# One float32 tile of attention probabilities in place of 16-bit high and low parts

## The chip, the cores and the metric

The kernel runs on one core of a Trainium2 chip. The metric is the device time of one execution in microseconds (us). TensorE is called PE here, VectorE DVE, ScalarE ACT, GpSimd POOL, as in the profile.

## What is computed

Two layers over x of 8 batches, 128 tokens and 128 channels: a cross-attention block with three routed experts (layer 0), and a block of self-attention, cross-attention and an MLP with modulated norms (layer 1). The change lies in the two attentions of layer 1, each with 16 heads of width 8:

```python
x_norm = modulate(_ln(x), shift_a, scale_a)
q, k, v = jnp.split(x_norm @ W_qkv + b_qkv, 3, axis=-1)
...
attn_w = jax.nn.softmax(jnp.einsum('bhqd,bhkd->bhqk', q, k) * scale, axis=-1)
attn_out = jnp.einsum('bhqk,bhkd->bhqd', attn_w, v)
...
c_attn_w = jax.nn.softmax(jnp.einsum('bhqd,bhsd->bhqs', q_c, k_c) * scale, axis=-1)
c_attn_out = jnp.einsum('bhqs,bhsd->bhqd', c_attn_w, v_c)
```

All inputs and the output are float32.

## The kernel before

Everything stays in SBUF; ten loads bring inputs and weights, three stores bring the result out. The order of the work is written out by hand: the lists START, ITEM, SIDE_WORK and END (L58 to L130) are joined by schedule() into one list of steps, and each engine runs those of the steps that it has a part in, in that order. A step's name on PE is the matmul (mix), and with _out it is what an engine does with the result (mix_out). Semaphores order the engines among each other; each PSUM bank is claimed by PE once its last reader has counted up (claim, L351).

Layer 1's attention is a loop over 16 items: item i is batch i % 8 of the self-attention (i below 8) or of the cross-attention. One item has these steps.

- scores, four chunks of four heads (L593): PE multiplies queries with block-diagonal keys that DMAs lay out; VectorE reduces each chunk to the negated maximum of every row (L911), the guard.
- guard and guard_t: VectorE splits the guard into two bf16 parts (L920, L921), PE transposes them (L601), VectorE copies that out (L928).
- probs1, four chunks: PE makes the transposed scores (L614) and adds the guard by four more matmuls (L617), in PSUM banks 3 and 4 by turns. ScalarE takes the exponential of a chunk twice, into the float32 ring pf (L1103) and into the 16-bit tile ph (L1106). GpSimd subtracts the two and writes the low part pl in 16 bits (L1192).
- mix: for each head PE multiplies ph (L633) and pl (L634), as stationary operands, with the head's values. These are 25 columns in bf16: high, middle and low part of eight values, and a one for the row sum. So a mix is 32 matmuls in bank 5.
- mix_out: VectorE takes the reciprocal of the sums (L940), adds the three parts (L941) and multiplies (L944).

The values come from a projection of four batches at a time (values, L574). VectorE writes the high part (L902) and the remainder vrest (L903), and GpSimd makes the middle and low parts of it (L1184, L1185).

ITEM weaves the items: while the probs chunks of item i run, PE also does the scores of item i + 1, and between probs chunk 2 and chunk 3 the mix of item i - 1. The mix is followed by probs chunk 3 and the transposition of the next guard; on VectorE, mix_out stands between the guard's split and the copy of its transpose. SIDE_WORK puts the rest of layer 0 and the projections of layer 1 into gaps of the items: transpositions (L374), projections (L550, L652), selector matmuls that spread heads into slots (L558, L560), norms (L765). Items 3, 7, 11 and 13, counted by the mix that ends them, have none between two mixes.

Of the kernel before, what the change touches and what calls it, by code (L numbers as in the profile page):

```python
# [13 lines left out]
P = 128  # L14
NB = 8
# [7 lines left out]
NC = 4  # L23
HC = NH // NC
NM = 4
VW = 3 * D + 1
NI = 2 * NB
NR = 2
PR = 3
EPS0 = 1e-5  # L30
EPS1 = 1e-6
SCALE0 = float(P) ** -0.5
# [132 lines left out]
def pixart_block(nc, x, ctx, ctx_turned, first, hidden_w, second, layer1, late, bias_rows, out):  # L165
    steps = schedule()

    with ExitStack() as stack:
        def sb(name, shape, dt=F32):
            return stack.enter_context(nc.sbuf_tensor(name, shape, dt))  # L170
# [74 lines left out]
        low = sb("low", [P, 2, HN], F32R)  # L245

        diag = sb("diag", [P, NR, 2, HC, NC, P], F32R)
        vals = sb("vals", [P, 2, NB, NH, VW], BF16)
        vrest = sb("vrest", [P, HN])
        slots = sb("slots", [P, NB, 2, NC, P], F32R)  # L250
        slots_k, slots_q = slots[:, :, 0], slots[:, :, 1]

# [16 lines left out]
        def part(at, n):  # L269
            return arena1[:, at:at + n]  # L270
# [3 lines left out]
        p0 = part(3072, 1024).rearrange("p (b n) -> p b n", b=NB)  # L274
        p0_t = part(4096, 1024).rearrange("p (b n) -> p b n", b=NB)

        pf = part(0, PR * HN).rearrange("p (r n) -> p r n", r=PR)
        ph = part(1536, 2048).bitcast(F16).rearrange("p (r c n) -> p r c n", r=2, c=NC)
        pl = part(3584, 2048).bitcast(F16).rearrange("p (r c n) -> p r c n", r=2, c=NC)
        attn = part(5632, 1024).rearrange("p (b n) -> p b n", b=NB)  # L280
        attn_t = part(6656, 512)
        y_t = part(7168, 512)
# [5 lines left out]
            "x_in0", "x_in1", "ctx_in", "ctx_turned_in", "first_in", "hidden_w_in", "second_in", "layer1_in",  # L288
            "late_in", "rows_in", "out_done",

            "pool", "ident_made", "pair_sel_made", "diag_zero", "rstd_made", "rows_split", "values_low", "p_low",

            "hat_t_made", "kq_w_made", "anchor_made", "mod_made", "kq_made",
            "v0_made", "s0_made", "p0_t_made", "ev_made", "gate1_made", "hidden_made", "router_made", "probs_t_made",
# [4 lines left out]
            "vec", "vec_const", "cols_ready", "kq_w_ready", "abias_ready", "mod_ready", "moments_ready", "hat_ready",  # L299
            "kq_ready", "s0_max", "p0_ready", "ev_ready", "router_ready",  # L300
            "probs_centered", "router_p_ready", "gate_ready", "routed_ready", "delta_t_ready", "res_ready",
            "low_ready", "slots_first", "values_rest", "guard_ready", "guard_t_ready", "scores_read", "mix_read",
            "attn_ready", "y_ready",

            "head_sel_ready", "silu_c_ready", "hat_t_ready", "v0_ready", "s0_exp", "p0_t_ready", "gate_h_ready",
            "hidden_ready", "probs_exp", "gate_tanh", "routed_t_ready", "high_ready", "slots_rest",
            "p_high", "attn_t_ready", "mlp1_ready")}
        diag_in = [sem(f"diag_in{r}") for r in range(NR)]
        diag_k_in = sem("diag_k_in")

# [35 lines left out]
        def _(pe):  # L346
# [21 lines left out]
            def free():  # L368
                return side or ALL
# [193 lines left out]
            def values_(n):  # L563
                a, g = VALUES[n]
                if a:
                    normed("c", g)
                else:
                    normed("1", g)
                src, w = ((norm_t, wqkv1[:, 2, :]), (ctx_hat_t, wkvc[:, 1, :]))[a]
                if n == 0:  # L570
                    pe.wait_ge(S["layer1_in"], 16)
                o = claim(("values", n), "values_rest", n + 1, free())
                for j in range(HB):
                    last = pe.matmul(o[:, j * P:(j + 1) * P], tok(src, g * HB + j), w, start=True, stop=True)  # L574
                last.then_inc(S["values_made"], 1)
# [28 lines left out]
            def probs1_(i, c):  # L604

                b = i % NB
                if c == 0:
                    pe.wait_ge(diag_in[i % NR], 16 * HC * (i // NR + 1))
                    pe.wait_ge(S["guard_t_ready"], i + 1)
                    if i == 0:  # L610
                        pe.wait_ge(S["head_sel_ready"], 1)
                bank = [3, 4][(i * NC + c) % 2]
                o = claim(("probs1", i, c), "p_high", i * NC + c + 1, [bank])
                pe.matmul(o, slots_k[:, b, c, :], diag[:, i % NR, 0, :, c, :],  # L614
                          start=True, stop=False)
                for j in range(HC):
                    last = pe.matmul(o[:, j * P:(j + 1) * P], head_sel[:, c * HC + j, :], guard_t[:, i % 2, :],  # L617
                                     start=False, stop=(j == HC - 1))
                last.then_inc(S["scores_t_made"], 1)
                if (i, c) == (NI - 1, NC - 1):  # L620
                    side.extend([3, 4])

            def mix_(i):
                a, b = divmod(i, NB)
                if b % HB == 0:
                    pe.wait_ge(S["values_low"], VALUES.index((a, b // HB)) + 1)
                pe.wait_ge(S["p_high"], NC * (i + 1))
                pe.wait_ge(S["p_low"], NC * (i + 1))
                o = claim(("mix", i), "mix_read", i + 1, [5])
                for h in range(NH):  # L630
                    c, j = divmod(h, HC)
                    at = o[:, h * VW:(h + 1) * VW]
                    pe.matmul(at, ph[:, i % 2, c, j * P:(j + 1) * P], vals[:, a, b, h, :], start=True, stop=False)  # L633
                    last = pe.matmul(at, pl[:, i % 2, c, j * P:(j + 1) * P], vals[:, a, b, h, :],  # L634
                                     start=False, stop=True)
                last.then_inc(S["mix_made"], 1)
                if i == NI - 1:
                    side.append(5)
# [69 lines left out]
        def _(dve):  # L708
# [8 lines left out]
            def bank(key):  # L717
                return banks[:, bank_of[key], :]
# [4 lines left out]
            dve.memset(vals[:, :, :, :, 3 * D:VW].rearrange("p a b h o -> p (a b h o)"), 1.0)  # L723
# [171 lines left out]
            def values_(n):  # L895
                a, g = VALUES[n]
                dve.wait_ge(S["values_made"], n + 1)
                if n:
                    dve.wait_ge(S["values_low"], n)
                o = bank(("values", n)).rearrange("p (x d) -> p x d", d=D)  # L900
                v = vals[:, a, g * HB:(g + 1) * HB].rearrange("p b h w -> p (b h) w")
                link(dve.tensor_copy(v[:, :, 0:D], o))  # L902
                dve.tensor_tensor(vrest[:, :].rearrange("p (x d) -> p x d", d=D), o, v[:, :, 0:D], ALU.subtract)\  # L903
                    .then_inc(S["values_rest"], 1)

            def scores_(i, c):
                n = i * NC + c
# [23 lines left out]
            def mix_(i):  # L931
                dve.wait_ge(S["mix_made"], i + 1)
                b = i % NB
                if i >= NB and i % HB == 0:
                    dve.wait_ge(S["attn_t_made"], i // HB - 1)
                if i:
                    dve.wait_ge(S["attn_ready"], i)
                o = bank(("mix", i))[:, 0:NH * VW].rearrange("p (h w) -> p h w", w=VW)
                t = attn[:, b, :].rearrange("p (h d) -> p h d", d=D)
                dve.reciprocal(rden[:], o[:, :, 3 * D])  # L940
                dve.tensor_reduce(t, o[:, :, 0:3 * D].rearrange("p h (s d) -> p h d s", s=3), AX_X, ALU.add)\  # L941
                    .then_inc(S["mix_read"], 1)
                dve.wait_ge(S["mix_read"], i + 1)
                dve.tensor_tensor(t, t, rden[:, :].unsqueeze(2).to_broadcast([P, NH, D]), ALU.mult)\  # L944
                    .then_inc(S["attn_ready"], 1)

            def gated(out, o, bias, which, b0, nb):
# [43 lines left out]
        def _(act):  # L991
# [103 lines left out]
            def probs1_(i, c):  # L1095

                n = i * NC + c
                if n == 0:
                    act.wait_ge(S["ev_made"], NHALF)
                act.wait_ge(S["scores_t_made"], n + 1)  # L1100
                if n >= PR:
                    act.wait_ge(S["p_low"], n - PR + 1)
                act.activation(pf[:, n % PR, :], bank(("probs1", i, c)), ACT.Exp, scale=SCALE1)  # L1103
                if i >= 2 and c == 0:
                    act.wait_ge(S["mix_made"], i - 1)
                act.activation(ph[:, i % 2, c, :], bank(("probs1", i, c)), ACT.Exp, scale=SCALE1)\  # L1106
                    .then_inc(S["p_high"], 1)

            def attn_t_(p):
                act.wait_ge(S["attn_t_made"], p + 1)  # L1110
# [23 lines left out]
        def _(pool):  # L1134
# [43 lines left out]
            def values_(n):  # L1178

                a, g = VALUES[n]  # L1180
                v = vals[:, a, g * HB:(g + 1) * HB].rearrange("p b h w -> p (b h) w")
                r = vrest[:, :].rearrange("p (x d) -> p x d", d=D)
                pool.wait_ge(S["values_rest"], n + 1)
                link(pool.tensor_copy(v[:, :, D:2 * D], r))  # L1184
                pool.tensor_tensor(v[:, :, 2 * D:3 * D], r, v[:, :, D:2 * D], ALU.subtract)\  # L1185
                    .then_inc(S["values_low"], 1)

            def probs1_(i, c):

                n = i * NC + c  # L1190
                pool.wait_ge(S["p_high"], n + 1)
                pool.tensor_tensor(pl[:, i % 2, c, :], pf[:, n % PR, :], ph[:, i % 2, c, :], ALU.subtract)\  # L1192
                    .then_inc(S["p_low"], 1)

            mine = {"stats": stats_, "anchor_out": anchor_, "split": split_, "values_out": values_,
                    "probs1_out": probs1_}
            for st in steps:
                if st[0] in mine:
                    mine[st[0]](*st[1:])
# [102 lines left out]
```

## Time and profile before

| | us |
|---|---|
| median of two runs | 241.94 |
| the two runs | 240.21, 243.66 |
| the profiled execution, as timed | 239.12 |
| its span, first to last instruction | 237.3 |

The profile is of one execution. A time in its rows is counted from the span's start. A matmul that the program issues in float32 stands in the trace as two loads of weights (PEld) and two matmuls; a busy matmul lasts until its result is out, so that matmuls in a row overlap, and their cost to each other is the distance of their starts.

### The profile page before, as it was taken

To read this page: it belongs to the slowest core of one execution; us is meant where nothing else is said; L and a number is where in the kernel's file an instruction comes from. 1 tells how busy PE (TensorE), PEld (TensorE's weight loads), DVE (VectorE), ACT (ScalarE), POOL (GpSimd) and SP (SyncE) were. 2 spreads that over 40 slices of the span, in tenths; PEclk is the share of its full clock that TensorE was granted. 3 is DMA by queue.
4 is the path that set the end of the run, shared out by engine and by line. 5 is a ranking of instruction groups with operands and counts; after the bars stand their busy time and mean duration, and the time that the engine had idled before them with its cause. 6 is when DMAs were issued, how large, how long until landed. Compare 5 with 4: busy or idle time off the path is not lost.

```text
span 237.3 us, 4248 instructions
## 1 busy us (share of the span) xinstructions
PE 195.6 (82%) x1457; PEld 126.1 (53%) x1457; DVE 165.6 (70%) x389; ACT 137.2 (58%) x290; POOL 107.3 (45%) x111
## 2 busy tenths in 40 slices
PE   1709999998999899748778888879969988869995
PEld 0306855595445587425345555555635656655583
DVE  6892579096514598986469895899897898973432
ACT  5003628833586634655447766786648776768551
POOL 1690039033200054762038672577565487876200
PEclk9999999999999999997999999999999999979999
DMA  6980000000001522300045302043421343100002
GB/s 188 411 310 0 0 4 0 1 0 3 0 0 36 122 66 50 84 1 3 0 110 114 90 13 56 22 93 90 91 55 33 88 93 91 44 4 0 0 3 88
DMA packets 7269, 14.59 MB, mean 61 GB/s; under 512 B 1488, under 2 KB 1872, under 8 KB 7120
## 3 DMA queue, kind: packets, MB, share of 16 engines
q1 hardware_dynamic: 7248, 14.32, 22.0%
q8 instruction: 12, 0.20, 0.3%
q14 instruction: 9, 0.07, 0.1%
HBM read 5.40 MB, written 0.52 MB: 25 GB/s over the span
## 4 chain that ended last, share of the span: by engine, by line
PE 46%; DVE 33%; issue 9%; DMA 5%; SPq 3%; ACT 2%; POOL 1%; DVEq 0%; ACTq 0%
DVE hat L765 8%; DVE guard L911 7%; PE banks L374 5%; PE banks L449 4%; PE banks L450 4%; PE banks L558 3%; PE banks L684 3%; PE banks L593 3%; PE banks L675 3%; DVE bn L751 3%; DMA diag<-slots 2%; DMA res<-in_x_dram 2%; PE banks L614 2%; PE banks L514 2%; PE banks L550 2%
## 5 line engine op out<-in xcount | busy, mean ns | idle before, releaser
L1192 POOL TENSOR_TENSOR arena<-arena 128x512 f16<-128x512 f32 x64 | 73.2, 1167 | 38.0 <-ACT arena L1106 38.0
L1103 ACT ACTIVATE arena<-banks 128x512 f32<-128x512 f32 x64 | 38.7, 605 | 23.6 <-PE banks L617 23.5
L911 DVE TENSOR_REDUCE guard<-banks 128x4 f32<-128x512 f32 x64 | 41.1, 682 | 8.2 <-PE banks L593 7.8
L1106 ACT ACTIVATE arena<-banks 128x512 f16<-128x512 f32 x64 | 38.8, 607 | 0.0
L614 PE MATMUL banks<-diag,slots 128*128 128x512 f32 x64 | 30.1, 470 | 2.5 <-issue 1.6
L593 PE MATMUL banks<-diag,slots 128*128 128x512 f32 x64 | 28.4, 480 | 2.9 <-DMA diag<-slots 1.1
L617 PE MATMUL banks<-guard_t,head_sel 128*128 128x128 bf16 x256 | 26.2, 227 | 0.0
L617 PEld LDWEIGHTS banks<-guard_t,head_sel 128*128 128x128 bf16 x256 | 14.9, 100 | 14.4 <-issue 12.5
L1184 POOL CAST vals<-vrest 128x512 bf16<-128x512 f32 x4 | 2.8, 703 | 43.5 <-DVE vrest L903 43.5
L765 DVE TENSOR_SCALAR hat<-res,moments,rstd 128x128 f32<-128x128 f32 x32 | 19.4, 866 | 3.5 <-POOL rstd L1159 3.5
L1092 ACT CAST slots<-banks 128x512 fp32r<-128x512 f32 x24 | 13.5, 591 | 12.4 <-PE banks L560 12.2
L1038 ACT ACTIVATE arena<-banks,abias 128x128 f32<-128x128 f32 x56 | 15.7, 375 | 5.1 <-PE banks L450 4.8
L558 PE MATMUL banks<-high,slot_sel 128*128 128x512 f32 x32 | 14.6, 457 | 4.2 <-DVE low L881 1.2
L1157 POOL TENSOR_SCALAR var_eps<-moments 128x4 f32<-128x4 f32 (+1 forms) x11 | 2.5, 229 | 34.4 <-DVE moments L754 34.2
L374 PE MATMUL banks<-ident,hat 128*128 128x128 f32 x40 | 7.8, 324 | 11.9 <-DVE hat L765 11.9
L614 PEld LDWEIGHTS banks<-diag,slots 128*128 128x128 f32 x64 | 12.4, 194 | 7.7 <-issue 3.9
L633 PE MATMUL banks<-vals,arena 128*128 128x25 bf16 x256 | 15.1, 175 | 0.3 <-issue 0.3
L633 PEld LDWEIGHTS banks<-vals,arena 128*128 128x128 f16 x256 | 14.2, 96 | 1.6 <-issue 1.4
L634 PE MATMUL banks<-vals,arena 128*128 128x25 bf16 x256 | 15.0, 174 | 0.0
L593 PEld LDWEIGHTS banks<-diag,slots 128*128 128x128 f32 x64 | 11.2, 189 | 6.0 <-DMA diag<-slots 1.4
L374 PEld LDWEIGHTS banks<-ident,hat 128*128 128x128 f32 x40 | 5.5, 166 | 16.0 <-DVE hat L765 15.3
L634 PEld LDWEIGHTS banks<-vals,arena 128*128 128x128 f16 x256 | 13.8, 97 | 0.1
(146 smaller groups left out, 393.4 us busy)
## 6 DMA issues: line engine op xcount, KB each, us to landing
diag<-slots SPq DMA_DIRECT2D x48, 128.0 KB, 2.4
diag<-slots SPq DMA_DIRECT2D x32, 64.0 KB, 2.0
hidden_sb<-in_hidden_w_dram SPq DMA_DIRECT2D x1, 1348.5 KB, 8.4
layer_sb<-in_layer_dram SPq DMA_DIRECT2D x1, 768.0 KB, 10.6
late_sb<-in_late_dram SPq DMA_DIRECT2D x1, 640.0 KB, 12.2
res<-in_x_dram SPq DMA_DIRECT2D x2, 256.0 KB, 4.3
arena<-in_ctx_turned_dram SPq DMA_DIRECT2D x1, 512.0 KB, 5.2
ctx_tok<-in_ctx_dram SPq DMA_DIRECT2D x1, 512.0 KB, 9.2
```

The source lines that it names most:

```text
L374: last = pe.transpose(o[:, j * P:(j + 1) * P], src[:, b0 + j, :], ident[:, :])
L558: pe.matmul(o, slot_sel[:, k, c].rearrange("p j s d -> p (j s d)"), high[:, n % 2, :], start=True, stop=False)
L593: pe.matmul(o, slots_q[:, b, c, :], diag[:, (i - 1) % NR, 1, :, c, :], start=True, stop=True).then_inc(S["scores_made"], 1)
L614: pe.matmul(o, slots_k[:, b, c, :], diag[:, i % NR, 0, :, c, :], start=True, stop=False)
L617: last = pe.matmul(o[:, j * P:(j + 1) * P], head_sel[:, c * HC + j, :], guard_t[:, i % 2, :], start=False, stop=(j == HC - 1))
L633: pe.matmul(at, ph[:, i % 2, c, j * P:(j + 1) * P], vals[:, a, b, h, :], start=True, stop=False)
L634: last = pe.matmul(at, pl[:, i % 2, c, j * P:(j + 1) * P], vals[:, a, b, h, :], start=False, stop=True)
L765: last = dve.tensor_scalar(hat[:, k % 2, j, :], t[:, b0 + j, :], moments[:, n, j, 0:1], rstd[:, n, j:j + 1], ALU.subtract, ALU.mult)
L911: dve.tensor_reduce(guard[:, i % 2, c * HC:(c + 1) * HC], by_batch(bank(("scores", i, c))), AX_X, ALU.max, negate=True).then_inc(S["scores ...
L1103: act.activation(pf[:, n % PR, :], bank(("probs1", i, c)), ACT.Exp, scale=SCALE1)
L1106: act.activation(ph[:, i % 2, c, :], bank(("probs1", i, c)), ACT.Exp, scale=SCALE1)\
L1192: pool.tensor_tensor(pl[:, i % 2, c, :], pf[:, n % PR, :], ph[:, i % 2, c, :], ALU.subtract)\
```

## The change

ScalarE takes one exponential a chunk, into one float32 tile of two items, and GpSimd's subtraction goes. The values are stored in float32 as eight columns and a one, so that VectorE's remainder and GpSimd's two instructions per projection go as well. Each head of a mix is one float32 matmul with nine moving columns. VectorE's part of the mix is the reciprocal and one product that reads PSUM. Semaphores are renamed and dropped accordingly; the lists of steps stay as they are.

```diff
-VW = 3 * D + 1
+VW = D + 1
...
-        vals = sb("vals", [P, 2, NB, NH, VW], BF16)
-        vrest = sb("vrest", [P, HN])
+        vals = sb("vals", [P, 2, NB, NH, VW])
...
-        pf = part(0, PR * HN).rearrange("p (r n) -> p r n", r=PR)
-        ph = part(1536, 2048).bitcast(F16).rearrange("p (r c n) -> p r c n", r=2, c=NC)
-        pl = part(3584, 2048).bitcast(F16).rearrange("p (r c n) -> p r c n", r=2, c=NC)
+        probs = part(0, 2 * NC * HN).rearrange("p (r c n) -> p r c n", r=2, c=NC)
...
-                    pe.wait_ge(S["values_low"], VALUES.index((a, b // HB)) + 1)
-                pe.wait_ge(S["p_high"], NC * (i + 1))
-                pe.wait_ge(S["p_low"], NC * (i + 1))
-                o = claim(("mix", i), "mix_read", i + 1, [5])
+                    pe.wait_ge(S["values_ready"], VALUES.index((a, b // HB)) + 1)
+                pe.wait_ge(S["probs_ready"], NC * (i + 1))
+                o = claim(("mix", i), "attn_ready", i + 1, [5])
                 for h in range(NH):
                     c, j = divmod(h, HC)
-                    at = o[:, h * VW:(h + 1) * VW]
-                    pe.matmul(at, ph[:, i % 2, c, j * P:(j + 1) * P], vals[:, a, b, h, :], start=True, stop=False)
-                    last = pe.matmul(at, pl[:, i % 2, c, j * P:(j + 1) * P], vals[:, a, b, h, :],
-                                     start=False, stop=True)
+                    last = pe.matmul(o[:, h * VW:(h + 1) * VW], probs[:, i % 2, c, j * P:(j + 1) * P],
+                                     vals[:, a, b, h, :], start=True, stop=True)
...
-                link(dve.tensor_copy(v[:, :, 0:D], o))
-                dve.tensor_tensor(vrest[:, :].rearrange("p (x d) -> p x d", d=D), o, v[:, :, 0:D], ALU.subtract)\
-                    .then_inc(S["values_rest"], 1)
+                dve.tensor_copy(v[:, :, 0:D], bank(("values", n)).rearrange("p (x d) -> p x d", d=D))\
+                    .then_inc(S["values_ready"], 1)
...
-                dve.reciprocal(rden[:], o[:, :, 3 * D])
-                dve.tensor_reduce(t, o[:, :, 0:3 * D].rearrange("p h (s d) -> p h d s", s=3), AX_X, ALU.add)\
-                    .then_inc(S["mix_read"], 1)
-                dve.wait_ge(S["mix_read"], i + 1)
-                dve.tensor_tensor(t, t, rden[:, :].unsqueeze(2).to_broadcast([P, NH, D]), ALU.mult)\
+                link(dve.reciprocal(rden[:], o[:, :, D]))
+                dve.tensor_tensor(attn[:, b, :].rearrange("p (h d) -> p h d", d=D), o[:, :, 0:D],
+                                  rden[:, :].unsqueeze(2).to_broadcast([P, NH, D]), ALU.mult)\
                     .then_inc(S["attn_ready"], 1)
...
-                if n >= PR:
-                    act.wait_ge(S["p_low"], n - PR + 1)
-                act.activation(pf[:, n % PR, :], bank(("probs1", i, c)), ACT.Exp, scale=SCALE1)
                 if i >= 2 and c == 0:
                     act.wait_ge(S["mix_made"], i - 1)
-                act.activation(ph[:, i % 2, c, :], bank(("probs1", i, c)), ACT.Exp, scale=SCALE1)\
-                    .then_inc(S["p_high"], 1)
+                act.activation(probs[:, i % 2, c, :], bank(("probs1", i, c)), ACT.Exp, scale=SCALE1)\
+                    .then_inc(S["probs_ready"], 1)
...
-            def probs1_(i, c):
-
-                n = i * NC + c
-                pool.wait_ge(S["p_high"], n + 1)
-                pool.tensor_tensor(pl[:, i % 2, c, :], pf[:, n % PR, :], ph[:, i % 2, c, :], ALU.subtract)\
-                    .then_inc(S["p_low"], 1)
```

On PE, around the mix of an item of the middle of the loop, the order before is this (diag and slots are the operands of the scores, arena the tile that holds the probabilities, vals the values):

```order
L593 MATMUL banks<-diag,slots 128x512
L614 MATMUL banks<-diag,slots 128x512
L617 MATMUL banks<-guard_t,head_sel 128x128 x4
L633 MATMUL banks<-vals,arena 128x25
L634 MATMUL banks<-vals,arena 128x25
```

and after the change it is this:

```order
L589 MATMUL banks<-diag,slots 128x512
L610 MATMUL banks<-diag,slots 128x512
L613 MATMUL banks<-guard_t,head_sel 128x128 x4
L627 MATMUL banks<-vals,arena 128x9 x16
L610 MATMUL banks<-diag,slots 128x512
L613 MATMUL banks<-guard_t,head_sel 128x128 x4
```

The pair L633 and L634, sixteen times over, is one matmul per head now; chunks, mix and the chunk behind the mix keep their places.

On VectorE, one item of the middle of the loop before, from the reduction of the scores to the copy of the guard's transpose:

```order
L911 TENSOR_REDUCE guard<-banks 128x4 x4
L920 CAST guard_pair<-guard 128x16
L921 TENSOR_TENSOR guard_pair<-guard,guard_pair 128x16
L940 RECIPROCAL rden<-banks 128x16
L941 TENSOR_REDUCE arena<-banks 128x128
L944 TENSOR_TENSOR arena<-arena,rden 128x128
L928 COPY guard_t<-banks 128x128
```

and after:

```order
L900 TENSOR_REDUCE guard<-banks 128x4 x4
L909 CAST guard_pair<-guard 128x16
L910 TENSOR_TENSOR guard_pair<-guard,guard_pair 128x16
L928 RECIPROCAL rden<-banks 128x16
L929 TENSOR_TENSOR arena<-banks,rden 128x128
L917 COPY guard_t<-banks 128x128
```

The sum over three parts is gone, and the copy of the guard's transpose still stands behind the mix's instructions.

## Rows read from the trace of the kernel before

**Rows 1.** The page, part 1: busy us, share of the span, instructions

```profile
PE 195.6 (82%) x1457; PEld 126.1 (53%) x1457; DVE 165.6 (70%) x389; ACT 137.2 (58%) x290; POOL 107.3 (45%) x111
```

**Rows 2.** The page, part 4: the chain that ended last, by engine

```profile
PE 46%; DVE 33%; issue 9%; DMA 5%; SPq 3%; ACT 2%; POOL 1%; DVEq 0%; ACTq 0%
```

**Rows 3.** The page, part 5: the largest group (busy us, mean ns, idle before, releaser)

```profile
L1192 POOL TENSOR_TENSOR arena<-arena 128x512 f16<-128x512 f32 x64 | 73.2, 1167 | 38.0 <-ACT arena L1106 38.0
```

**Rows 4.** Stretches of the loop and the tail, busy us and granted clock

```profile
95.80:125.00 29.20, 20.95 (x156) 12.02 (x154) 20.25 (x41) 15.22 (x31) 12.32 (x13) 0.94 0.15 37
125.00:163.28 38.28, 31.61 (x323) 20.00 (x320) 32.58 (x69) 26.70 (x51) 24.14 (x23) 1.00 0.31 72
163.28:194.76 31.48, 26.86 (x266) 17.20 (x263) 27.36 (x59) 22.12 (x43) 19.60 (x19) 1.00 0.29 68
194.76:206.84 12.08, 10.42 (x130) 7.49 (x128) 11.20 (x29) 9.00 (x18) 9.88 (x11) 1.00 0.28 67
206.84:219.41 12.57, 10.48 (x111) 6.98 (x108) 7.31 (x20) 9.81 (x20) 9.09 (x10) 0.86 0.01 2
219.41:237.30 17.89, 14.85 (x93) 10.39 (x93) 6.30 (x18) 7.48 (x17) 1.87 (x4) 1.00 0.09 30
```

**Rows 5.** Timeline of PE: float32 passes with eight columns; the last mix, L633

```profile
26.05 1.42 PEld L393 LDWEIGHTS banks<-first_sb,hidden_sb 128*128 128x128 f32 x12
...
219.41 0.17 PE L633 MATMUL banks<-vals,arena 128*128 128x25 bf16 x1 [0.29 <-issue]
...
220.17 0.17 PE L633 MATMUL banks<-vals,arena 128*128 128x25 bf16 x1
```

**Rows 6.** Timeline: spacing without waits, and the clean item from mix 10 to 11

```profile
154.20 0.22 PE L601 MATMUL banks<-ident_h,guard_pair 128*128 128x128 bf16 x1 [0.35 <-ACT slots L1092]
...
154.97 0.39 PE L614 MATMUL banks<-diag,slots 128*128 128x512 f32 x1
...
155.72 0.40 PE L614 MATMUL banks<-diag,slots 128*128 128x512 f32 x1
...
189.07 0.18 PE L633 MATMUL banks<-vals,arena 128*128 128x25 bf16 x1
...
189.88 0.48 PE L614 MATMUL banks<-diag,slots 128*128 128x512 f32 x1
...
190.88 0.23 PE L601 MATMUL banks<-ident_h,guard_pair 128*128 128x128 bf16 x1 [0.28 <-DVE guard_pair L921]
...
191.98 0.21 DVE L928 COPY guard_t<-banks 128x128 bf16<-128x128 bf16 x1
...
192.29 0.48 PE L614 MATMUL banks<-diag,slots 128*128 128x512 f32 x1 [0.25 <-issue]
...
194.18 0.19 PEld L614 LDWEIGHTS banks<-diag,slots 128*128 128x128 f32 x1 [0.44 <-ACT arena L1106]
```

**Rows 7.** Side passes: the chain from 58 us, and selector pairs in the timeline

```profile
58.12 0.86 PE banks L449 x2
...
59.84 0.44 PE banks L374 x4
...
171.94 0.48 PE L558 MATMUL banks<-high,slot_sel 128*128 128x512 f32 x1
...
172.49 0.40 PE L558 MATMUL banks<-high,slot_sel 128*128 128x512 f32 x1
```

**Rows 8.** VectorE lines: duration ns min/median/max; three norms in the timeline

```profile
L903 DVE TENSOR_TENSOR vrest<-banks,vals x4: 691/692/692, 47.9 to 121.0; 128x512 f32<-128x512 f32 x4
...
L921 DVE TENSOR_TENSOR guard_pair<-guard,guard_pair x16: 174/1076/1112, 82.5 to 208.0; 128x16 bf16<-128x16 f32 x16
...
L765 DVE TENSOR_SCALAR hat<-res,moments,rstd x32: 312/340/6811, 9.0 to 226.0; 128x128 f32<-128x128 f32 x32
...
104.21 3.39 DVE L765 TENSOR_SCALAR hat<-res,moments,rstd 128x128 f32<-128x128 f32 x3 [0.90 <-POOL rstd L1159]
```

**Rows 9.** Timeline: the last transposition of the attention, behind the last mix

```profile
221.46 0.44 PE L374 MATMUL banks<-ident,arena 128*128 128x128 f32 x2
```

More of the change, by code:

```diff
@@ L25 @@
 NM = 4
-VW = 3 * D + 1
+VW = D + 1
 NI = 2 * NB
 NR = 2
-PR = 3
 EPS0 = 1e-5
@@ L289, in pixart_block @@
             "late_in", "rows_in", "out_done",
-            "pool", "ident_made", "pair_sel_made", "diag_zero", "rstd_made", "rows_split", "values_low", "p_low",
+            "pool", "ident_made", "pair_sel_made", "diag_zero", "rstd_made", "rows_split",
             "hat_t_made", "kq_w_made", "anchor_made", "mod_made", "kq_made",
@@ L301, in pixart_block @@
             "probs_centered", "router_p_ready", "gate_ready", "routed_ready", "delta_t_ready", "res_ready",
-            "low_ready", "slots_first", "values_rest", "guard_ready", "guard_t_ready", "scores_read", "mix_read",
+            "low_ready", "slots_first", "values_ready", "guard_ready", "guard_t_ready", "scores_read",
             "attn_ready", "y_ready",
@@ L306, in pixart_block @@
             "hidden_ready", "probs_exp", "gate_tanh", "routed_t_ready", "high_ready", "slots_rest",
-            "p_high", "attn_t_ready", "mlp1_ready")}
+            "probs_ready", "attn_t_ready", "mlp1_ready")}
         diag_in = [sem(f"diag_in{r}") for r in range(NR)]
@@ L571, in values_ @@
                     pe.wait_ge(S["layer1_in"], 16)
-                o = claim(("values", n), "values_rest", n + 1, free())
+                o = claim(("values", n), "values_ready", n + 1, free())
                 for j in range(HB):
@@ L612, in probs1_ @@
                 bank = [3, 4][(i * NC + c) % 2]
-                o = claim(("probs1", i, c), "p_high", i * NC + c + 1, [bank])
+                o = claim(("probs1", i, c), "probs_ready", i * NC + c + 1, [bank])
                 pe.matmul(o, slots_k[:, b, c, :], diag[:, i % NR, 0, :, c, :],
@@ L722, in _ @@
             dve.memset(guard_pair[:], 0.0)
-            dve.memset(vals[:, :, :, :, 3 * D:VW].rearrange("p a b h o -> p (a b h o)"), 1.0)
+            dve.memset(vals[:, :, :, :, D:VW].rearrange("p a b h o -> p (a b h o)"), 1.0)
             dve.wait_ge(S["ident_made"], 1)
@@ L897, in values_ @@
                 dve.wait_ge(S["values_made"], n + 1)
-                if n:
-                    dve.wait_ge(S["values_low"], n)
-                o = bank(("values", n)).rearrange("p (x d) -> p x d", d=D)
                 v = vals[:, a, g * HB:(g + 1) * HB].rearrange("p b h w -> p (b h) w")
-                link(dve.tensor_copy(v[:, :, 0:D], o))
-                dve.tensor_tensor(vrest[:, :].rearrange("p (x d) -> p x d", d=D), o, v[:, :, 0:D], ALU.subtract)\
-                    .then_inc(S["values_rest"], 1)
+                dve.tensor_copy(v[:, :, 0:D], bank(("values", n)).rearrange("p (x d) -> p x d", d=D))\
+                    .then_inc(S["values_ready"], 1)
             def scores_(i, c):
@@ L938, in mix_ @@
                 o = bank(("mix", i))[:, 0:NH * VW].rearrange("p (h w) -> p h w", w=VW)
-                t = attn[:, b, :].rearrange("p (h d) -> p h d", d=D)
-                dve.reciprocal(rden[:], o[:, :, 3 * D])
-                dve.tensor_reduce(t, o[:, :, 0:3 * D].rearrange("p h (s d) -> p h d s", s=3), AX_X, ALU.add)\
-                    .then_inc(S["mix_read"], 1)
-                dve.wait_ge(S["mix_read"], i + 1)
-                dve.tensor_tensor(t, t, rden[:, :].unsqueeze(2).to_broadcast([P, NH, D]), ALU.mult)\
+                link(dve.reciprocal(rden[:], o[:, :, D]))
+                dve.tensor_tensor(attn[:, b, :].rearrange("p (h d) -> p h d", d=D), o[:, :, 0:D],
+                                  rden[:, :].unsqueeze(2).to_broadcast([P, NH, D]), ALU.mult)\
                     .then_inc(S["attn_ready"], 1)
@@ L1176, in split_ @@
                 pool.memset(share[:], 1.0 / 32).then_inc(S["rows_split"], 1)
[L1178 to L1186, printed above, removed]
-            def probs1_(i, c):
-                n = i * NC + c
-                pool.wait_ge(S["p_high"], n + 1)
-                pool.tensor_tensor(pl[:, i % 2, c, :], pf[:, n % PR, :], ph[:, i % 2, c, :], ALU.subtract)\
-                    .then_inc(S["p_low"], 1)
-            mine = {"stats": stats_, "anchor_out": anchor_, "split": split_, "values_out": values_,
-                    "probs1_out": probs1_}
+            mine = {"stats": stats_, "anchor_out": anchor_, "split": split_}
             for st in steps:
```

## The prediction

> **What bounds the kernel now.** I read four things, in this order. First the page's busy shares: TensorE's matmuls are busy for 195.6 us of the 237.3 us span, and VectorE, ScalarE and GpSimd follow with 165.6, 137.2 and 107.3 us [rows 1]. Second the chain that ended last: PE 46%, DVE 33%, ACT 2%, POOL 1% [rows 2]. The reader is to see that the two engines that the change relieves most, POOL and ACT, hardly stand on that chain: the biggest group of the page, 64 subtractions on POOL (73.2 us) [rows 3], is work beside the path. Third, the stretches of the attention loop, cut where mixes 0, 2, 7, 11, 13 and 15 begin [rows 4]. From mix 0 to mix 15 (95.8 to 219.4 us) PE is busy for 100.3 of 123.6 us, so there is room on PE, but not much, and the clock is full in three of the five. Fourth, one item without side work from its mix to the next, 189.07 to 194.76 us [rows 6]: 5.69 us, in which PE runs its own passes and waits in three places: 1.00 us from probs chunk 3 to the guard's transposition (189.88 to 190.88), 1.41 us from there to the next probs chunk 0 (190.88 to 192.29, with the copy of the guard's transpose at 191.98, behind the mix's three instructions on VectorE), and before chunk 2 for a bank that the second exponential still reads (0.44 us in the row at 194.18).
>
> **The added price, on PE.** A mix is now 32 matmuls with 16-bit stationary operands. In the last mix the starts of the first and the sixteenth head stand at 219.41 and 220.17 [rows 5]: 0.76 us for 15 heads, 0.0507 per head, 0.0253 per matmul, 0.81 us per mix. The new mix is 16 float32 matmuls with nine moving columns. The nearest row is a float32 matmul with eight moving columns (L393): six matmuls of the program are 12 weight loads in the trace, two passes each, in 1.42 us; the last load lasts 0.19, so eleven steps take 1.23 us, 0.112 per pass [rows 5]. Sixteen heads are 32 passes, 32 x 0.112 = 3.58 us. The edit adds 3.58 - 0.81 = 2.77 us per mix, 16 x 2.77 = 44.3 us in all. That the width hardly matters is seen from its neighbours: four passes with 128 columns take 0.44 us, 0.11 each [rows 7]. From below the price is the 0.025 of the 16-bit passes, from above twice 0.112 for a mix that falls on the half clock. I take 0.112, a row of the same kind.
>
> **What hides of it.** I walk the clean item again with the new numbers, the mix starting at 0. Its passes end at 3.58. Probs chunk 3 behind it takes about 0.5 (a scores pass and a probs chunk together take 0.75, 154.97 to 155.72 [rows 6]; two thirds of it for the chunk is an estimate), so the guard's transposition starts at 4.1. Guard and its rest are ready by then, since VectorE computed them under the mix: of the 1.00 us from chunk 3 to the transposition, 0.5 was that wait, and it is gone. From the transposition to probs chunk 0 it is 0.77 where nothing else holds it (154.20 to 154.97 [rows 6]). VectorE's part of the mix is reciprocal and product alone, some 0.6 us behind the last result (3.8 to 4.4; an estimate: behind the last mix, with nothing beside it, the three instructions take about 1.0 [rows 5, 9], and the middle one goes), and the copy of the guard's transpose still fits behind it. Then 0.75 for chunk 0 with a scores pass, 0.75 for chunk 1 with the last one, without the bank wait since ScalarE reads each bank once, and 0.5 for chunk 2: 3.58 + 0.5 + 0.77 + 1.5 + 0.5 = 6.87 us against 5.69. So 1.6 of the 2.77 us hide and 1.18 stay.
>
> Items with side work carry its passes on PE. With the waits covered by the longer mix, such an item is 6.87 plus its side passes. These are 0.86 for a float32 projection of 512 columns, 0.44 for four transpositions and 0.51 for a selector pair (0.55 from 171.94 to 172.49, a little less in a run of them) [rows 7]. Items 4 and 8 carry two projections and two sets of transpositions, 2.6: 9.5 each. Items 5 and 9 carry six selector pairs, a projection and a transposition, 4.37, and keep some 0.9 of waits in the chain from the transposition over ScalarE's copy, the projection, the high and the low part to the selectors: 12.1 each. Items 6 and 10 carry two selector pairs: 7.9. Item 12 carries a set of transpositions and the output projection with its bias, 1.5: 8.4. Items 3, 7, 11 and 13 are clean. Item 14 has no scores passes left but 1.3 of transpositions and projection: 7.2. Item 15 is a mix, one chunk and three projections, 6.7.
>
> By the stretches of [rows 4]: mixes 2 to 7 go from 38.28 to 6.87 + 9.5 + 12.1 + 7.9 + 6.87 = 43.2, so +4.9. Mixes 7 to 11 go from 31.48 to 9.5 + 12.1 + 7.9 + 6.87 = 36.4, +4.9. Mixes 11 to 13 go from 12.08 to 15.3, +3.2. Mixes 13 to 15 go from 12.57 to 13.9, +1.3. In the tail the last transposition of the attention waits for the last mix and starts 2.05 us behind it (219.41 to 221.46 [rows 5, 9]). After, mix and one projection on PE make that 3.58 + 0.86 = 4.5, so +2.45: nothing hides there. Mixes 0 to 2 (29.2 us) hang on a chain over VectorE: 2 x 2.77 = 5.5 comes on, and some 5.3 goes off. That is three normalizations that take 3.39 us beside POOL's subtractions and 0.34 each in the median (2.4), one remainder of the values (0.7) [rows 8], two guard waits (1.0) and three bank waits (1.2): +0.2. Before the first mix one remainder of the values (0.7) goes from VectorE's path. The sum is 4.9 + 4.9 + 3.2 + 1.3 + 2.45 + 0.2 - 0.7 = 16.25 us.
>
> **What I cost at nothing.** The second exponential, one of ScalarE's two readings of each chunk, gives back only the bank wait counted above; PE's passes hide the rest. POOL's 64 subtractions are off the path. Their indirect cost is VectorE's: the guard's remainder (L921) lasts 0.174 us alone and 1.076 in the median, which is beside POOL [rows 8]. The Trainium skill (SBUF — State Buffer, "Who interferes with whom") says that a VectorE instruction with two SBUF inputs contends with a GpSimd instruction that reads SBUF, and this row agrees. By that rule alone 16 x 0.9 = 14.4 us would come back in the guard; in this walk it falls under the longer mix. If that cover were missing (a cheap mix), it would count 0.5 us an item. The copy of the values into float32 replaces one into 16 bits, with the same 512 elements from PSUM. The new product reads PSUM at one operand where the old one read SBUF; I take it as equal. The mix's bank is now free after the product and not after the sum, some 0.3 us later, with whole chunks to go before the next mix. The one exponential waits, as the second one did, for the mix two items back, which stands ahead of the chunk on PE. No DMA moves.
>
> **Against the runs.** The profiled execution took 239.12 us, span 237.3 and 1.8 around it. The sum gives 239.1 + 16.25 = 255.4, in round numbers 255. The two runs shown lie 1.1 and 4.5 us above that execution and their median 2.8 above it, so 255 is on the low side against the median; the range takes that in.
>
> **The rivals.**
>
> A, the other side, faster: float32 passes with so few columns run at the pace of the 16-bit ones. Then the mix stays at 0.81 us. Per item the guard's wait of 0.5 and the bank's 0.4 go and VectorE's part of the mix is about 0.3 shorter, 16 x 1.2 = 19, and with the 2.4 of the normalizations the time is about 218. It decides below 0.08 us per pass: my 16.25 us spread over 512 passes are 0.032 each, and 0.112 - 0.032 is no change. For it speaks that the chunks would then be free of both relieved engines; against it the L393 row, at 0.112. The Trainium skill (TensorE: Matmul & The Clock Gate, "Back-to-back issue gap") puts matmuls of 1 to 64 columns at an issue floor of about 25 ns, by which this rival would be the result; the L393 passes disagree with it. The same page ("Weight-path perf modes — Fast Weight Load (FWL) and DoubleRow") keeps its faster weight load from float32, which would explain the two rows.
>
> B, nearly everything hides: side-work items have more slack than I give them, and only the four clean items, item 15 (2.05) and the tail pay, 4 x 1.18 + 2.05 + 2.45 = 9.2, less 0.7 for the beginning: 247.6, with 246 as its lower end. For it speaks that PE idles 23 us from mix 0 to mix 15 by [rows 4]; against it, that many of these waits come after the mix in PE's order, where a longer mix covers nothing.
>
> C, less hides: the chains over VectorE and ScalarE behind each mix keep their waits (0.5 to 1 us an item), or the granted clock halves on mixes. It is 1.00 in most stretches and 0.86 in mixes 13 to 15 and 0.94 in mixes 0 to 2 [rows 4]: 0.06 x 29.2 x 2 = 3.5 us at the lower of its two levels, 1.2 against 2.4 GHz, which on a mix would cost 1.75 us. Ten items with 0.8 more and one or two such stretches make about 265.
>
> D, the two-pass form is not what the program gets for this shape (four loads a product): each mix another 3.58 us, 57 in all, over 310. The twelve loads for six matmuls speak against it.
>
> **How the numbers follow.** The forecast, 248 to 263, gets 0.77, A 0.03, B 0.08, C 0.11, D 0.01. About 2% can be told from no change. Below 237.1 lies A alone, 0.03; within 2%, up to 246.8, most of B, 0.07; the rest, 0.90, is slower. The range reaches to B's lower end and C's value, 246 to 266.
>
> **What would show it.** Right: 32 passes per mix at 0.112, first to last start 3.46 us; clean mixes 6.9 us apart; no wait of the guard's transposition for the guard's remainder, nor of a probs chunk for an exponential; the last transposition 4.5 us behind the last mix's first pass; guard remainders at 0.17 us; POOL down to some 30 us (107.3 - 73.2, and what it did for the values) and ScalarE's busy time well down, with no gain from either. Wrong: passes under 0.08; clean items below 6.2 or above 7.5 us; stretches 2 to 7 and 7 to 11 that grow by much less than 5 us each while the passes cost what I say (B), or by much more (C).

## The result, and the profile after

The changed kernel takes 284.08 us in the median of eleven runs (275.24 to 294.30), the kernel before 240.40 us (238.96 to 243.66, ten runs). The ratio, taken from the executions at the highest clock, is 1.1525, with a 95% interval of 1.1433 to 1.1617. The forecast was 255 us, 246 to 266: the direction was right, the size was not. The changed kernel's own runs spread by 7%, and the longer ones have, with small exceptions, the lower granted clock of TensorE: 275.24 us at a mean clock of 0.900, 294.30 us at 0.830. The profiled execution took 280.69 us, with a span of 278.5.

The page of the changed kernel, parts 1 and 2, and the chain of part 4, which answer to [rows 1, 2]:

```profile
PE 252.3 (91%) x1457; PEld 182.2 (65%) x1457; DVE 136.3 (49%) x369; ACT 109.3 (39%) x226; POOL 26.6 (10%) x39
...
PEclk9957999999999979799999977777979759975799
...
PE 79%; DVE 12%; DMA 3%; issue 2%; ACT 2%; SPq 1%; POOL 0%; DVEq 0%; ACTq 0%
```

The reader is to see three things. The work that the change removes is gone: POOL fell from 107.3 to 26.6 us, ACT from 137.2 to 109.3, VectorE from 165.6 to 136.3. PE rose from 195.6 to 252.3 us with as many instructions as before, and its share of the chain from 46% to 79%. And in the loop and the tail, the last 27 of the 40 slices, the row of the granted clock has eleven sevens and two fives.

The stretches between the same mixes as in [rows 4] (mixes 0, 2, 7, 11, 13, 15 and the end). A row has start and end, the length, the busy us of PE, PEld, DVE, ACT and POOL with their instructions, the granted clock (PEclk), the share of the DMA engines and their GB/s:

```profile
95.98:128.23 32.25, 27.48 (x156) 18.20 (x153) 14.34 (x38) 11.55 (x22) 1.25 (x2) 0.89 0.13 32
128.23:174.91 46.68, 45.63 (x323) 35.23 (x320) 24.88 (x64) 17.93 (x31) 1.26 (x2) 0.93 0.27 63
174.91:219.06 44.15, 43.34 (x265) 33.03 (x263) 20.96 (x55) 15.37 (x26) 1.29 (x2) 0.81 0.21 48
219.06:237.71 18.65, 18.40 (x131) 15.20 (x128) 8.38 (x27) 5.47 (x9) 1.26 (x2) 0.82 0.17 40
237.71:256.61 18.90, 18.85 (x110) 14.67 (x108) 4.68 (x18) 8.06 (x14) 0.94 (x2) 0.73 0.02 4
256.61:278.50 21.89, 18.99 (x94) 14.10 (x92) 5.88 (x17) 6.37 (x15) 0.94 (x2) 0.92 0.07 25
```

The shortfall of the clock times the stretch, doubled, is the time at the lower level of 1.2 GHz: 0.11 x 32.25 x 2 = 7.1 us in the first, and 50.8 us over the six. Before, it was 3.5 us in the first stretch and 3.5 in mixes 13 to 15 [rows 4]. Where these half-clock times lie is seen around mixes 8 and 9 (the same view of narrower stretches, and the timeline of PE):

```profile
184.70:191.50 6.80, 6.80 (x53) 5.63 (x53) 4.74 (x16) 1.79 (x3) 1.29 (x2) 1.00 0.01 2
191.50:194.90 3.40, 3.40 (x12) 2.31 (x11) 2.17 (x7) 1.19 (x2) 0.00 (x0) 0.50 0.00 0
194.90:205.20 10.30, 9.62 (x65) 7.32 (x65) 4.63 (x10) 4.59 (x8) 0.00 (x0) 1.00 0.20 51
205.20:208.60 3.40, 3.28 (x12) 2.10 (x11) 0.64 (x3) 1.77 (x3) 0.00 (x0) 0.50 0.02 5
```

```profile
187.56 3.69 PE L627 MATMUL banks<-vals,arena 128*128 128x9 f32 x32
...
201.40 3.63 PE L627 MATMUL banks<-vals,arena 128*128 128x9 f32 x32
...
205.66 0.63 PE L554 MATMUL banks<-high,slot_sel 128*128 128x512 f32 x1
...
206.08 0.63 PE L556 MATMUL banks<-low,slot_sel 128*128 128x512 f32 x1
...
206.51 0.63 PE L610 MATMUL banks<-diag,slots 128*128 128x512 f32 x1
...
209.52 0.40 PE L610 MATMUL banks<-diag,slots 128*128 128x512 f32 x1
```

A mix runs its 32 passes in 3.69 us at the full clock (187.56 to 191.25). Then, from 191.5 on, the clock is at half for 3.4 us; the same happens at 205.2 behind the mix of 201.40. What pays is what stands behind the mix: selector and probs passes start 0.42 us apart (205.66, 206.08, 206.51) and last 0.63, where the same pass lasts 0.40 at 209.52. PE does not idle ahead of these two falls; the engine is busy with the mix. So it is with the others: from mix 0 on the clock falls twelve times, and each time within 1.6 us of the start of a mix's last pass. Mixes 2, 3, 4 and 12 have no fall beside them.

### The profile page after: what moved, and what is told of

Same layout as the page of the kernel before. It is cut to its first block, busy times and chain, and to the rows that moved or that the text cites. A ratio compares the mean times of both kernels' runs of the same rounds, so it can differ in the third digit from the quotient of the medians.

```text
span 278.5 us, 4038 instructions
## 1 busy us (share of the span) xinstructions
PE 252.3 (91%) x1457; PEld 182.2 (65%) x1457; DVE 136.3 (49%) x369; ACT 109.3 (39%) x226; POOL 26.6 (10%) x39
## 4 chain that ended last, share of the span: by engine, by line
PE 79%; DVE 12%; DMA 3%; issue 2%; ACT 2%; SPq 1%; POOL 0%; DVEq 0%; ACTq 0%
PE banks L627 21%; PE banks L610 7%; PE banks L589 6%; PE banks L613 6%; DVE hat L758 5%; PE banks L370 5%; PE banks L510 4%; PE banks L668 4%; PE banks L546 3%; PE banks L445 3%; PE banks L446 3%; PE banks L554 3%; PE banks L677 3%; PE banks L556 2%; DMA res<-in_x_dram 2%
## 5 line engine op out<-in xcount | busy, mean ns | idle before, releaser
L627 PEld LDWEIGHTS banks<-vals,arena 128*128 128x128 f32 x512 | 60.8, 198 | 1.0 <-issue 0.8
L627 PE MATMUL banks<-vals,arena 128*128 128x9 f32 x512 | 60.9, 260 | 0.0
L589 PE MATMUL banks<-diag,slots 128*128 128x512 f32 x64 | 32.2, 543 | 1.7 <-DVE res L863 0.8
L610 PE MATMUL banks<-diag,slots 128*128 128x512 f32 x64 | 33.1, 517 | 0.0
L928 DVE RECIPROCAL rden<-banks 128x16 f32<-128x16 f32 x16 | 4.1, 257 | 52.5 <-PE banks L627 52.5
L758 DVE TENSOR_SCALAR hat<-res,moments,rstd 128x128 f32<-128x128 f32 x32 | 15.2, 737 | 3.5 <-POOL rstd L1142 3.5
L610 PEld LDWEIGHTS banks<-diag,slots 128*128 128x128 f32 x64 | 14.8, 232 | 3.1 <-issue 1.4
L589 PEld LDWEIGHTS banks<-diag,slots 128*128 128x128 f32 x64 | 13.0, 220 | 4.7 <-issue 1.8
L556 PE MATMUL banks<-low,slot_sel 128*128 128x512 f32 x32 | 14.2, 444 | 0.0
L445 PE MATMUL banks<-norm_t,hidden_sb 128*128 128x512 f32 (+1 forms) x24 | 12.3, 593 | 0.3 <-DVE arena L803 0.3
L554 PEld LDWEIGHTS banks<-high,slot_sel 128*128 128x128 f32 x32 | 6.8, 211 | 8.5 <-issue 7.8
L446 PE MATMUL banks<-arena,hidden_sb 128*128 128x512 f32 (+1 forms) x24 | 12.3, 592 | 0.0
```

Source lines behind the costliest of these rows:

```text
L445: pe.matmul(o, lhs(0), half(x_hat_t, g), start=True, stop=False)
L446: return pe.matmul(o, lhs(1), half(ev_t, g), start=False, stop=True)
L554: pe.matmul(o, slot_sel[:, k, c].rearrange("p j s d -> p (j s d)"), high[:, n % 2, :], start=True, stop=False)
L556: pe.matmul(o, slot_sel[:, k + 1, c].rearrange("p j s d -> p (j s d)"), low[:, n % 2, :], start=False, stop=True).then_inc(S["sel_made"], 1)
L589: pe.matmul(o, slots_q[:, b, c, :], diag[:, (i - 1) % NR, 1, :, c, :], start=True, stop=True).then_inc(S["scores_made"], 1)
L627: last = pe.matmul(o[:, h * VW:(h + 1) * VW], probs[:, i % 2, c, j * P:(j + 1) * P], vals[:, a, b, h, :], start=True, stop=True)
```

## The experiments

Three theories stood. G: prices and walk of the prediction are right, and the rest of the loss is the granted clock, which falls behind mixes because their passes stream nine columns only. L: the clock falls, but because of the float32 weight loads, whatever streams behind them. W: the waits behind the mix are longer than walked, and the clock falls because PE waits.

**128 moving columns.** Only the number of columns changes, and the place of some tiles, since a pad stands behind the values. If a pass is bound by its weight load, it should not get longer.

```diff
+MOVING = 128
...
-                    last = pe.matmul(o[:, h * VW:(h + 1) * VW], probs[:, i % 2, c, j * P:(j + 1) * P],
-                                     vals[:, a, b, h, :], start=True, stop=True)
+                    last = pe.matmul(o[:, h * VW:h * VW + MOVING], probs[:, i % 2, c, j * P:(j + 1) * P],
+                                     vals_flat[:, a, b, h * VW:h * VW + MOVING], start=True, stop=True)
```

> The changed kernel with 128 moving columns per head instead of 9: the further columns come from the values behind the head's own, later heads overwrite what they write, and the result is the same. Theory G (price and walk are right; the rest of the loss is TensorE's granted clock, which falls behind mixes because passes with nine columns leave the array almost nothing to do): a pass stays at 0.112 us, the half-clock stretches behind the mixes go, mean clock 0.97 or more, clean items 6.8 to 6.9 us, time 252 to 259 us. Rival L (the float32 weight loads bring the clock down, whatever columns follow): clock 0.83 to 0.90 as now, 275 to 292 us. Rival W (waits behind the mix are longer than walked, and the clock falls because TensorE waits): clock and time as now, 275 to 292 us.

It took 257.73 us in the median (257.47 to 258.97), ratio 1.076 (1.0706 to 1.0814), at a mean clock of 0.999 in the profiled execution. The same stretches of its span, and its row of the clock:

```profile
PEclk9999999999999999999999999999999999999999
```

```profile
95.46:124.44 28.98, 24.32 (x156) 16.50 (x153) 14.39 (x38) 11.56 (x22) 1.26 (x2) 1.00 0.16 36
124.44:168.62 44.18, 42.74 (x323) 33.38 (x320) 24.49 (x64) 17.73 (x31) 1.27 (x2) 1.00 0.27 60
168.62:206.08 37.46, 35.88 (x265) 28.11 (x263) 20.50 (x55) 14.90 (x27) 1.25 (x2) 1.00 0.26 57
206.08:221.52 15.44, 15.18 (x130) 12.87 (x128) 8.43 (x27) 5.41 (x10) 1.27 (x2) 1.00 0.31 67
221.52:235.46 13.94, 13.79 (x110) 11.44 (x108) 4.62 (x18) 7.19 (x13) 0.95 (x2) 1.00 0.03 6
235.46:255.74 20.28, 17.35 (x94) 13.05 (x92) 5.87 (x17) 7.14 (x17) 0.95 (x2) 0.98 0.08 27
```

From mix 0 to the end this is 160.28 us, the changed kernel's rows add up to 182.52: 22.2 us for 50.8 us at half clock, 0.44 us for each. This difference lies in the items in which the changed kernel's clock falls, and in no other. From mix 2 to mix 5 its clock is full, and these items take 29.15 us in both (the changed kernel first, then 128 columns):

```profile
128.23:157.38 29.15, 28.10 (x204) 21.34 (x202) 17.21 (x45) 11.99 (x21) 1.26 (x2) 1.00 0.27 63
```

```profile
124.44:153.59 29.15, 28.10 (x204) 21.33 (x202) 17.03 (x45) 12.01 (x21) 1.27 (x2) 1.00 0.29 63
```

With more columns on the same loads the falls are gone, so L and W fall as the cause of this part; G holds.

**32 moving columns.** The same edit with 32.

> The same with 32 moving columns. Theory G: a pass stays at 0.112 us; clock and time between the changed kernel's and those with 128 columns, 255 to 280 us. Rivals L and W: as the changed kernel, 275 to 292 us.

271.82 us in the median of four runs, 261.41 at a mean clock of 0.954 to 277.81 at 0.895. That is between the two, as G has it, though one run of the four lies in the rivals' range. In the profiled execution the clock is 0.90 over the 174.54 us from mix 0 to the end: some 35 us at half, against 50.8 with nine columns.

**The mix in four parts.** The passes stay, their neighbours change: four heads behind each probs chunk.

```diff
                 last.then_inc(S["scores_t_made"], 1)
+                if i:
+                    mix_part(i - 1, c)
```

> The changed kernel with the mix cut in four: four heads (eight passes, 0.9 us) behind each probs chunk of the next item, in place of all sixteen heads between chunks 2 and 3. The same passes in all. Theory G: no stretch of 3.5 us holds sparse passes alone, so the clock falls less often, mean 0.93 or more, and the time is 250 to 270 us. Rival L: the same number of loads, clock 0.83 to 0.90, 275 to 292 us. Rival W: the waits behind the mix move with its last part; 275 us or more.

270.09 us (266.09 to 275.21), ratio 1.1178 (1.1059 to 1.1298). The profiled execution's clock is 0.936:

```profile
PEclk9968999999999999999959999999999999657599
```

In the loop the clock falls at one place, and most of the rest is in the last items and the tail, where no scores passes stand between the parts. So the sparse stretch counts, not the number of loads: L falls here too. The time stays above that with 128 columns. Part of this is the falls that are left. The other part is longer items: a clean one, an item without side work, takes 7.13 us (161.63 to 168.76) against 6.75 with 128 columns. There VectorE's reciprocal and product wait for the mix's last part, and the copy of the guard's transpose stands behind them, so that the next probs chunk starts 1.00 us behind the transposition (167.22 to 168.22), against 0.58 with 128 columns (218.41 to 218.99).

**One float32r pass.** Probabilities and values are rounded to float32r; ten columns.

```diff
-        vals = sb("vals", [P, 2, NB, NH, VW])
+        vals = sb("vals", [P, 2, NB, NH, VW], F32R)
...
-        probs = part(0, 2 * NC * HN).rearrange("p (r c n) -> p r c n", r=2, c=NC)
+        probs = sb("probs", [P, 2, NC, HN], F32R)
```

> The changed kernel with probabilities and values rounded to float32r and ten moving columns: one pass per head instead of two (what a float32 product keeps beyond float32r is left out). The price theory: 16 passes at 0.112 are 1.8 us per mix, 1.0 above the kernel before and 1.8 below the changed one; clean items 6.87 - 1.79 = 5.1 us against 5.69 before. Theory G: sparse stretches are half as long, so few falls, clock 0.95 or more, 230 to 242 us. Rival L: half the loads, clock 0.91 to 0.95, 245 to 260 us. Rival W: waits come back behind the shorter mix, 245 to 260 us at a full clock.

235.76 us (231.55 to 238.25) where the kernel before took 239.50 beside it. What a float32 product keeps beyond float32r is left out. Sixteen passes last 1.67 us from the first start to the last, 0.111 each; the clean item from mix 2 to mix 3 takes 4.97 us against the 5.1 expected. A few falls are left, with a mean clock of 0.956 in the profiled execution.

**One float32r pass, 200 columns.** The head's columns are repeated by a zero step, so that no memory is needed.

```diff
+WIDE = 20
...
-                    last = pe.matmul(o[:, h * VW:(h + 1) * VW], probs[:, i % 2, c, j * P:(j + 1) * P],
-                                     vals[:, a, b, h, :], start=True, stop=True)
+                    last = pe.matmul(o[:, h * VW:(h + WIDE) * VW].rearrange("p (r w) -> p r w", w=VW),
+                                     probs[:, i % 2, c, j * P:(j + 1) * P],
+                                     vals[:, a, b, h, :].unsqueeze(1).to_broadcast([P, WIDE, VW]), start=True, stop=True)
```

> The one-pass kernel with float32r, with each head's ten moving columns repeated 20 times by a zero step: 200 columns in a pass, later heads overwrite the surplus. Theory G: a pass stays near 0.112 us, no half-clock stretch behind mixes, and the falls that are left in the one-pass kernel (5 stretches, some 20 us at half clock, up to 1.7 us each) go: 226 to 232 us, faster than the kernel before by 3 to 5%. Rival L: clock and time as the one-pass kernel, 231 to 238 us. A rival on the pass: 200 columns make it longer than 0.112 us, up to 0.17, and the mix 2.7 us: 240 us or more.

229.90 us (228.07 to 230.49), ratio 0.9617 (0.9587 to 0.9647): faster than the kernel before. Its slowest run is 1.06 us below the fastest with ten columns (231.55). From mix 0 to the end its profiled execution is 6.0 us shorter than that with ten columns, and 5.9 of them lie in four items in which the clock fell there (behind mixes 3, 6, 8 and 10). Its passes last 0.115 us, and the loop and the tail have no half-clock stretch:

```profile
PEclk9985999999999999999999999999999999999999
```

**GpSimd's subtractions put back.** The 128-column kernel, with POOL subtracting each chunk from itself into a tile that nothing reads.

> The changed kernel with 128 moving columns and GpSimd's 64 subtractions put back, as work that nothing reads. The prediction held that under the longer mix GpSimd's work costs at most the three normalizations it slows (2.4 us), since VectorE's guard is covered: the time of the padded kernel (257.5 us) plus 0 to 4 us. Rival: the relief of VectorE from GpSimd is a large part of what hid the mix; then plus 8 us or more.

261.00 us (260.29 to 261.96), 3.3 us above the kernel without them: inside the 0 to 4 us. The four norms of mixes 0 to 1 show part of it, first without, then with POOL's work (timeline of both kernels):

```profile
105.70 1.12 DVE L763 TENSOR_SCALAR hat<-res,moments,rstd 128x128 f32<-128x128 f32 x4 [0.89 <-POOL rstd L1147]
```

```profile
105.57 2.55 DVE L764 TENSOR_SCALAR hat<-res,moments,rstd 128x128 f32<-128x128 f32 x4 [0.91 <-POOL rstd L1150]
```

That is 1.4 us. About as much again is the granted clock: PE waits longer for these norms (busy 0.72 of the 3.40 us from 104.60), and from 108.0 on the clock is at half for 3.4 us, which does not happen in the run without POOL's work; from the transposition behind the norms to mix 2 it is 19.08 us against 17.57. The clean items do not change (6.73 us from mix 2 to mix 3, 6.74 without). So 64 subtractions on POOL [rows 3] are worth about 3 us under the long mix, half of it, in the profiled execution, by way of the clock.

**The relief alone.** The kernel before with one exponential and no subtraction; both passes take the high part, and the low part of the probabilities is left out.

```diff
-                    last = pe.matmul(at, pl[:, i % 2, c, j * P:(j + 1) * P], vals[:, a, b, h, :],
+                    last = pe.matmul(at, ph[:, i % 2, c, j * P:(j + 1) * P], vals[:, a, b, h, :],
                                      start=False, stop=True)
```

> The kernel before without its second exponential and GpSimd's 64 subtractions: both passes of a head take the 16-bit high part, so the low part of the probabilities is left out (numerator and sum are doubled alike). PE keeps its 32 short passes per mix. This is what the change gives back where the mix does not get longer. By the walk the guard's wait (0.5) and the bank's (0.4) go in each item and 2.4 us of normalizations: 16 x 0.9 + 2.4 = 16.8 us, so about 223 us. Rival: the relief lies off the path, as the shares of the chain (ACT 2%, POOL 1%) suggest: 235 us or more.

223.10 us (221.41 to 224.74), ratio 0.9298 (0.927 to 0.9326). The walk's 223 is met, in part by luck. The clean item from mix 2 to mix 3 shrinks from 5.69 to 4.29 us, 1.4 where the walk had 0.9, and mix 0 starts 1.7 us earlier (94.14 after 95.81). Against that, two items in which the clock falls get longer (mix 6 to 7 from 5.94 to 7.54 us, mix 10 to 11 from 5.69 to 6.78). With the short mix the removed work is worth 16 us. With the long one only POOL's part was put back, and it is worth about 3; the second exponential was not.

**High part, one pass.** As the last, with the second pass gone as well.

> The kernel before without the low part of the probabilities, and without its second pass: one exponential a chunk into 16 bits, 16 passes of 25 columns per mix. Left out: the low part of the probabilities. Price theory: a mix is 16 x 0.025 = 0.4 us instead of 0.8. Where PE bounds the item (clean items of 4.3 us in the run with both passes) that is 0.4 us an item: 223.1 - 16 x 0.4 = 216.7, so 215 to 219 us. Rival: VectorE bounds the item by now and PE's saving is lost: 221 us or more.

222.27 us (221.24 to 224.31), ratio 0.9291 (0.9214 to 0.9367): no gain that can be told from the last one. Its clean item from mix 2 to mix 3 takes 4.11 us, against 4.29 with both passes: 0.18 of the 0.4 us that PE saves. So the rival is right that PE's saving is mostly lost. The trace speaks for VectorE as the bound: in that item it is busy for 3.94 of the 4.11 us and has no wait in the record. No run takes work from VectorE to show it apart.

## Why the prediction was wrong

The step that failed is the price of the granted clock. The sum has no term for it, and rival C gave it one or two stretches of 1.75 us. So C, at a chance of 0.11, had the right cause among its two, and sized it at 3.5 us at most. The trace of before showed the clock at 0.94 and 0.86 in two stretches [rows 4]; the prediction did not ask what PE did ahead of these falls and what the edit puts there. Before, both falls (at 108.3 and 210.7) came behind stretches in which PE waited for much of the time:

```profile
104.36:108.30 3.94, 0.39 (x4) 0.39 (x5) 3.94 (x5) 1.17 (x3) 3.16 (x3) 1.00 0.00 0
206.84:210.70 3.86, 2.06 (x45) 1.60 (x41) 3.76 (x9) 2.38 (x5) 3.86 (x5) 1.00 0.00 0
```

Those of the changed kernel are a consequence of the edit: behind mixes that stream nine columns a pass the clock halves, for 50.8 us from mix 0 to the end, and that costs 22.2 us. The experiment with 128 columns takes it away and leaves the rest standing at 257.7 us, which is 2.7 above the forecast and inside its range. The Trainium skill (TensorE: Matmul & The Clock Gate, "HAM oscillation — how this bites in real kernels") lets the clock fall where PE stands idle between bursts and advises to keep it busy. The two falls of the kernel before agree with that, with PE busy for 0.39 of 3.94 and 2.06 of 3.86 us ahead of them. Those of the changed kernel disagree: PE is busy in 6.80 of the 6.80 us ahead of the fall at 191.5, and what takes the fall away is more columns for the same passes.

The other steps, read from the changed kernel and from the one with 128 columns, where the clock is full:

- The price of the mix: 0.112 us per float32 pass, 3.46 us from first to last start and 2.77 us more per mix than before. Measured 3.38 to 3.44 us from first to last start in the changed kernel's mixes at full clock, 0.109 to 0.111 per pass, and 3.46 to 3.52 with 128 columns.
- A clean item: 6.87 us walked (its own terms add up to 6.85). Measured 6.75 in the changed kernel (mix 2 to mix 3), 6.74 to 6.76 for three with 128 columns. The fourth, from mix 12 to 13, takes 7.21 in both; with 128 columns a scores pass waits 0.26 us there for VectorE's reduction.
- The stretches: 43.2, 36.4, 15.3 and 13.9 us forecast; 44.18, 37.46, 15.44 and 13.94 measured with 128 columns. The two longer ones were forecast 1 us too low each: the items with side work take 0.1 to 0.7 us more than walked. Mixes 0 to 2: 29.4 forecast, 28.98 measured. That hit is in part luck: the sum starts from the 29.20 of before, which held 3.5 us at half clock, some 1.5 us by the 0.44 above (an estimate); with 128 columns they are gone, and the other relief came out some 1 us smaller than its 5.3.
- The tail: the last transposition 4.5 us behind the last mix's start; 4.44 measured with 128 columns (235.46 to 239.90).
- What was costed at nothing: the guard's remainder fell to 0.175 us, as the row below of the changed kernel shows, and it lies under the mix. The clean items, which are as long with POOL's subtractions as without, bear out that nothing came of it.

```profile
L910 DVE TENSOR_TENSOR guard_pair<-guard,guard_pair x16: 174/175/176, 83.4 to 238.9; 128x16 bf16<-128x16 f32 x16
```

- The beginning: 0.7 us less was forecast; mix 0 starts at 95.98 us after 95.81 before. The gain did not come, and 0.35 us less with 128 columns is no proof of it: with 32 columns and the same work ahead of mix 0 it starts at 93.93. The profiled execution of the changed kernel has low clock before the loop, too (the five and the seven in its first slices), which no run here sets apart.
- Rival A's amount: the relief with a cheap mix, 16.8 us by the walk of the experiment, was 15.8 (238.92 to 223.10). The rival itself falls: passes with nine columns cost 0.11 us.

## What to carry to other kernels

Replacing short 16-bit passes by float32 ones trades two 0.025 us passes for two of 0.11, and the work that goes from ScalarE and GpSimd helps only where it ends a wait: 16 us with the short mix; with the long one GpSimd's part is worth about 3. When an edit makes TensorE's stream sparse (long weight loads, few columns), price the clock as well, and try wider moving operands, which cost next to nothing here: a mix takes 3.43 us from first to last start with 9 columns and 3.52 with 128. Here a single float32r pass with repeated columns was faster than both kernels by keeping the relief and the clock, at the price of what float32 keeps beyond float32r.

## What the runs showed of the hardware that was not expected

- A pass with a four-byte stationary operand takes about 0.11 us with 9, 32 and 128 columns in float32 (31 steps in 3.43, 3.43 and 3.52 us) and with 10 in float32r, and 0.115 with 200 in float32r. Up to there the columns are nearly free; a float32 pass with 512 takes 0.43 (0.86 us for two in [rows 7]).
- The granted clock fell behind two kinds of stretch: where PE waited (0.39 us busy of 3.94 before), and where PE was busy throughout with passes of nine columns (6.80 of 6.80 in the changed kernel).
- Streaming columns that nobody needs makes the kernel faster: 284.08 us with 9, 257.73 with 128; 235.76 (231.55 at the least) with 10 and 229.90 (230.49 at the most) with 200 in float32r.
- Eleven runs of one program differed by 7% (275.24 to 294.30 us), and its clock with them (0.900 to 0.830).
